# One copy of the split keys and values in DRAM, and duplicate rows made by the loads of the stacks

## The diff under test

Each part is stored to DRAM once instead of twice, in the order (r, j, part, g, token), so that the 4 groups of one row lie in one run of 4 KB. The loads read each such row twice, through a dimension with a step of zero, into two partitions of the stack. Because one such pattern holds only one part of v, the load of `v_stack` becomes two, one for each part, into every second partition (6 loads a batch instead of 5). The heads of `k_stack` are laid out by r and then g, so that a partition's 4 KB lie together in SBUF too, and the scores address them so.

```diff
-STORES, LOADS = NS, R + 1
+STORES, LOADS = NS, R + 2
...
-        split_dram = nc.dram_tensor("split_dram", (2, 2, G, R, DH, NS, T), F32, kind="Internal").ap()
+        split_dram = nc.dram_tensor("split_dram", (2, 2, R, DH, 2, G, T), F32, kind="Internal").ap()
...
-            kept = (slice(2 * lo, 2 * lo + 2), slice(lo, NS, 2))[w]
             rows = (kv_hi, kv_lo)[lo][p]
-            eng.dma_start(split_dram[p, w, :, :, :, kept].rearrange("g r j s n -> (g r j) s n"),
-                          rows[:, w, :].bitcast(F32).unsqueeze(1).to_broadcast([128, 2, T]))\
+            eng.dma_start(split_dram[p, w, :, :, lo].rearrange("r j g n -> g (r j) n"), rows[:, w, :].bitcast(F32))\
                 .then_inc(split_stored[p], 16)
...
-            eng.dma_start(v_stack[p][:, :, :].bitcast(F32),
-                          split_dram[p, 1].rearrange("g r j s n -> (r j s) g n")).then_inc(stack_loaded[p], 16)
+            for lo in range(2):
+                eng.dma_start(v_stack[p][lo:128:2, :, :].rearrange("p g n -> p (g n)").bitcast(F32),
+                              split_dram[p, 1, :, :, lo].rearrange("r j g n -> (r j) (g n)").unsqueeze(1)
+                              .to_broadcast([R * DH, 2, G * T])).then_inc(stack_loaded[p], 16)
...
-            eng.dma_start(k_stack[p][32 * r:32 * r + 32, r:H:R, :].bitcast(F32),
-                          split_dram[p, 0, :, r].rearrange("g j s n -> (j s) g n")).then_inc(stack_loaded[p], 16)
+            eng.dma_start(k_stack[p][32 * r:32 * r + 32, r * G:(r + 1) * G, :].rearrange("p g n -> p (g n)").bitcast(F32),
+                          split_dram[p, 0, r].rearrange("j s g n -> (j s) (g n)").unsqueeze(1)
+                          .to_broadcast([2 * DH, 2, G * T])).then_inc(stack_loaded[p], 16)
...
-                        k_rows, v_rows = k_stack[p][:, h, cols], v_stack[p][:, g, :]
+                        k_rows, v_rows = k_stack[p][:, h % R * G + g, cols], v_stack[p][:, g, :]
```

## The computation

```python
q = (x @ Wq + bq).reshape(b, h, dh, t)
k = (x @ Wk + bk).reshape(b, h, dh, t)
v = (x @ Wv + bv).reshape(b, h, dh, t)
attn = jnp.einsum('bhdt,bhds->bhts', k, v) * temperature
attn = jax.nn.softmax(attn, axis=-1)
out = jnp.einsum('bhdt,bhts->bhds', q, attn)
...
x = x + ga * attention(h)          # h = layernorm(x) * (1 + ca) + sa
x = x + gb * ffn(h)                # h = layernorm(x) * (1 + cb) + sb
```

## The kernel as it stood

| what | value |
|---|---|
| time, median of 3 runs | 134.9 us (132.86 to 135.07) |
| profiled execution, slowest core | 131.5 us; the cores 126.7 to 131.7 us |
| busy: VectorE, TensorE, ScalarE, GpSimd | 84%, 75%, 59%, 50% of the span |
| DMA | 9.74 MB in 9340 packets, 8680 of them under 2 KB |
| HBM read, written | 5.89 MB, 3.68 MB |
| one store of a split part | 256 KB, 2.7 us (hi) or 3.1 us (lo) from issue to landing |
| one load of v_stack | 512 KB, 4.3 us |
| one load of k_stack | 128 KB, 4.5 us |

### Its profile

How to read it: one execution, slowest core, us unless ns; L and a number is a source line. 1 busy time by engine, 2 the same in 40 slices (tenths; PEclk the granted TensorE clock), 3 DMA queues, 4 the chain that set the end, 5 groups by cost and what they waited for, 6 DMA issues and landing times.

```text
span 131.5 us, 2864 instructions; the slowest of 8 cores (126.7 to 131.7 us)
## 1 busy us (share of the span) xinstructions
PE 99.2 (75%) x619; PEld 64.9 (49%) x619; DVE 109.8 (84%) x256; ACT 77.5 (59%) x296; POOL 66.3 (50%) x102
## 2 busy tenths in 40 slices
PE   4932999758879799859998569994886448798271
PEld 4922847536558354534455434552434227566260
DVE  1989689999875859898779999899999999597901
ACT  0330116899994999999899898897421202122020
POOL 6866407964820200487214056447579697394500
PEclk9997579985556999995999999999689975799985
DMA  2980000272918839272930000000000100100101
GB/s 52 214 250 0 2 0 0 82 243 55 260 47 272 284 73 254 47 231 94 252 68 0 0 5 5 0 0 0 0 2 7 40 0 0 36 4 2 40 0 40
DMA packets 9340, 9.74 MB, mean 74 GB/s; under 512 B 870, under 2 KB 8680, under 8 KB 9324
## 3 DMA queue, kind: packets, MB, share of 16 engines
q1 hardware_dynamic: 9036, 9.43, 25.9%
q10 hardware_dynamic: 288, 0.13, 0.3%
HBM read 5.89 MB, written 3.68 MB: 73 GB/s over the span
## 4 chain that ended last, share of the span: by engine, by line
PE 23%; ACT 23%; DVE 21%; issue 19%; POOL 7%; DMA 3%; DVEq 1%; SPq 0%; POOLq 0%; ACTq 0%
ACT probs L700 20%; PE score_ps L1275 5%; DVE neg_max L880 4%; PE bank L1334 4%; PE bank L1295 3%; DMA x_in<-x 3%; DVE xn L276 3%; PE bank L1412 2%; PE score_ps L1227 2%; PE score_ps L1412 2%; DVE h L1118 2%; PE bank L1316 1%; POOL hid_q L418 1%; POOL hid_q L399 1%; DVE hid_mag L851 1%
## 5 line engine op out<-in xcount | busy, mean ns | idle before, releaser
L700 ACT ACTIVATE probs<-score_ps,neg_max 128x256 f32<-128x256 f32 x128 | 59.0, 508 | 3.8 <-DVE neg_max L880 3.5
L880 DVE TENSOR_REDUCE neg_max<-score_ps 128x2 f32<-128x512 f32 x64 | 42.0, 678 | 5.0 <-PE score_ps L1275 5.0
L700 ACT ACTIVATION_READ_ACCUMULATOR probs<-score_ps,neg_max 128x1 f32 x128 | 30.8, 241 | 0.0
L1275 PE MATMUL score_ps<-v_stack,k_stack 128*128 128x256 f32 x96 | 23.3, 338 | 4.1 <-ACT probs L700 3.8
L1275 PEld LDWEIGHTS score_ps<-v_stack,k_stack 128*128 128x128 f32 x96 | 15.2, 201 | 16.7 <-issue 15.7
L1334 PE MATMUL bank<-probs,q_z 128*32 128x256 f32 x256 | 20.1, 408 | 3.2 <-DVE q_z L971 1.8
L1334 PEld LDWEIGHTS bank<-probs,q_z 128*32 128x32 f32 x256 | 6.2, 113 | 10.0 <-issue 6.8
L1275 PE MATMUL score_ps<-first_kv 32*128 32x256 f32 x32 | 8.6, 398 | 2.6 <-ACT probs L700 1.9
L740 ACT ACTIVATE hid_T<-bank 118x384 f32<-118x384 f32 x6 | 2.8, 490 | 11.9 <-PE bank L1399 11.7
L542 POOL TENSOR_TENSOR rstd<-var,minus_half 128x2 f32<-128x2 f32 x4 | 2.9, 735 | 12.2 <-DVE var L892 12.2
L1387 PE MATMUL bank<-wgu_T,h_T 128*128 128x352 f32 x12 | 5.7, 595 | 3.9 <-DVE silu_g L1029 3.9
(11 more groups left out here) (145 smaller groups left out, 208.3 us busy)
## 6 DMA issues: line engine op xcount, KB each, us to landing
split_dram<-kv_hi SPq DMA_DIRECT2D x6, 256.0 KB, 2.7
split_dram<-kv_lo SPq DMA_DIRECT2D x6, 256.0 KB, 3.1
v_stack<-split_dram SPq DMA_DIRECT2D x3, 512.0 KB, 4.3
k_stack<-split_dram SPq DMA_DIRECT2D x12, 128.0 KB, 4.5
mod_bc<-mod_dram SPq DMA_DIRECT2D x4, 256.0 KB, 4.1
x_in<-x SPq DMA_DIRECT2D x4, 128.0 KB, 3.5
out<-out_t SPq DMA_DIRECT2D x4, 128.0 KB, 1.7
w_ff<-w_ffn SPq DMA_DIRECT2D x2, 192.0 KB, 4.4
```

The costliest lines, as they stand in the source:

```text
L700: nc.scalar.activation(probs[p][:, h, a, :], score_ps[:, j % 4, a, :], ACT.Exp, bias=neg_max[:, p, n:n + 1], accum_out=row_sum[:, p, h, a: ...
L880: nc.vector.tensor_reduce(neg_max[:, b % 2, 2 * j:2 * j + 2 * heads], score_ps[:, banks, :, :].rearrange("p b a n -> p (b a) n"), AX.X, AL ...
L1275: done = nc.tensor.matmul(score_ps[:, j % 4, a, :], k_rows, v_rows, start=True, stop=True)
```

## On the chip

The kernel now needs 2.6% more time.

| what | before | after |
|---|---|---|
| time, median | 134.9 us | 137.17 us (136.97 to 138.05) |
| ratio of after to before | | 1.026, 95% interval 1.015 to 1.038 |
| profiled execution, slowest core | 131.5 us | 135.1 us (core 6); the cores 130.4 to 135.1 us |
| DMA | 9.74 MB, 9340 packets | 8.17 MB, 5404 packets |
| HBM written | 3.68 MB | 2.11 MB |

The change moved 1.57 MB less, in fewer packets, and the kernel became slower. Medians are over all runs of a kernel, while ratios compare only fast runs, those not slowed by a lower granted clock on a group of cores, so a ratio is not the quotient of the two medians (1.017 here).

The account below looks back on a forecast made before the run. The prediction took TensorE's wait for batch 1's stacks as the bound: stacks landing 0.9 us sooner, nothing added for batches 2 and 3, gave 134.9 - 0.9 = 134.0 us, range 131.8 to 135.4.

Parts of the forecast that it names:

- the last store was to land 1.0 us sooner: Batch 1's stack stores: 0.5 MB instead of 1 MB takes 1.0 us off the 3.8 us from last store's issue to first load.
- The prediction's rival: Stack loads: 4 KB packets spread badly over 16 DMA engines, loads take 2 us longer, 136.2 us; no chance of its own.
- The loads were a wash: Stack loads ahead of batch 1: one more issue of about 0.5 us against about 0.3 us gained by larger packets.
- the 0.9 us that it used: Batch 1's stacks land about 0.9 us sooner, so TensorE's wait of 1.25 us can shrink by 0.9.
- Batches 2 and 3 get their stacks well ahead of need: Stack loads of batches 2 and 3, issued at 47 and 61 us, come early enough that nothing is added there.
- The wait ahead of batch 1 was for the stacks: TensorE's 1.25 us idle before batch 1's first scores is a wait for the stacks, though the row names ScalarE's probs.

## Looking back

### Why the prediction was wrong

The prediction was 134.0 us, 0.9 us less than before; the change measured 137.17 us, 2.3 us more in the medians and 2.6% in the ratio.

**The main cause.** The change wrote each part of the split keys and values to DRAM as 4 groups of 32 rows, and the stores, whose slowest dimension in DRAM now had size 4 where it had been 128, ran on about a quarter of the DMA engines. The trace has a busy share of two tenths, at 57 to 98 GB/s in most slices, where the kernel before had 90% at 311 to 397 GB/s, and a packet took about 50 ns in both (50 and 53). The 0.5 MB of a batch took about 7 us, and the wait from the last store's issue to the first load grew from 3.8 to 5.6 us. With the same bytes written to 16 blocks instead of 4, the changed loads left as they were, the kernel took 133.2 us, 0.987 times the kernel before (0.974 to 1.001); with 4 blocks of adjacent rows, 137.4 us, 1.023 times (1.012 to 1.033); the change itself took 137.17 us, 1.026 times (1.015 to 1.038). The Trainium skill, in "DMA: Bandwidth & Descriptors", section "Why a DMA increments its semaphore by 16 and not by 1", states the rule: the number of engines is the largest one up to 16 that divides the slowest dimension, other than size 1, of both patterns. The traces agree: the engines' busy share during the stores was two tenths with size 4, four to five tenths with 8, and mostly seven to eight tenths with 16.

**The step that failed: the last store was to land 1.0 us sooner.** The prediction took the stores' 0.5 MB over the loads' 370 GB/s, which gave 1.4 us for the bytes, and came from 3.8 us between the last store's issue and the first load to 2.8 us. The diff turned the store's outermost size from 128 to 4, and the sum kept the rate of 16 engines. Measured over the cores, the gap was 5.6 us in the median: 1.8 us more and not 1.0 us less. With 16 blocks the gap was 2.8 us, as forecast. The forecast rate was not reached there, though: the stores moved mostly 168 to 250 GB/s, so that the 2.8 us came out is partly luck.

**The way to be slower was named, at the wrong transfer.** The prediction's rival was that pairs of 4 KB packets spread badly over the 16 engines, so that the loads take 2 us longer, at 136.2 us (its own 134.0 and 2 us give 136.0). Bad spread was the cause, but of the stores; that 136.2 lies near the measured time is chance. In the load patterns the slowest dimension has at least 16 entries, and each k_stack load landed in 3.2 us in the median on the page, where it took 4.5 us before.

**The loads were a wash: right in the time.** The prediction set one more issue of 0.5 us against a transfer 0.3 us faster (with the 1.0 us of the stores that makes 0.8 us, not the 0.9 us that it used). With the change's loads alone on the kernel before, the kernel took 133.9 us, 0.997 times the kernel before (0.992 to 1.002). Both terms were bigger than sized: six issues took 4.1 us against 2.3 for five, and the landings were about 1.0 us shorter (3.5 against 4.5 us for k_stack).

**"Batches 2 and 3 get their stacks well ahead of need": wrong for batch 2, already in the kernel before.** There the last stack load of batch 2 landed only 0.24 to 0.33 us ahead of its first scores on every core, as in batch 1, and TensorE had stood idle for a median of 0.4 us. So batch 2 had no slack, nothing that could absorb a delay of its stacks, and the prediction counted nothing for it. After, TensorE waited 1.8 to 3.1 us there. On core 6 the first scores came at 60.37 instead of 55.07 us: 2.4 us because batch 2's stores were issued that much later, 2.6 us because they were slow as well, and 0.3 us from the first load's issue on. Batch 3 had 2.5 us to spare before; after, it waited 0.2 to 0.34 us for its stacks on three cores, which is next to nothing.

**The wait ahead of batch 1 was for the stacks: right.** The prediction read TensorE's 1.25 us idle as such, though the row named ScalarE. When the stores became slower the wait grew to 2.5 to 3.1 us on all cores, and with stores to 16 blocks it fell to 1.0 us or less.

**What the idea was worth.** Stored once and spread over 8 blocks, the kernel took 133.0 us, 0.983 times the kernel before (0.976 to 0.990). A gain was there, and larger than the 0.7% that the prediction saw; with 16 blocks the interval (0.974 to 1.001) just reaches no gain. The spread of the stores cost about 3.5% on top of it: 1.023 against 0.987 between 4 and 16 blocks. Those kernels leave out the order of the rows; a store in the right order on more than 4 engines wasn't tried.

### What to carry to other kernels

Read the outermost size of both sides of every DMA that a change rewrites before pricing it by bytes: here a regrouping that put a dimension of 4 first cut the rate to a quarter, and half the bytes did not make up for it. A rate taken from a row holds only for a transfer with the same spread. And look at when each later stage's data lands against when it is used, not at when it is issued: a stage without slack takes the delay twice, once by its own transfer and once by the start that moved.

### What the runs showed that was not expected

- Fewer and larger packets did not shorten the issue on SyncE. One k_stack load took 324 ns to issue in the median before (32 rows of 4 pieces of 1 KB) and 560 to 584 ns with the zero step and runs of 4 KB; four of them took 2.7 us against 1.8. It goes with the loads' form: with these loads alone on the kernel before it was 552 to 569 ns. Which part of the pattern costs it wasn't tried.
- Eight blocks were enough. With them the stores moved at 131 to 188 GB/s in most slices and the first load went out 3.6 us after the last store's issue, 0.8 us later than with 16; the times, 133.0 and 133.2 us, can't be told apart. With 16 blocks the rate did not double again but was mostly 168 to 250 GB/s. An estimate from SyncE's rows gives a likely reason, which wasn't tested: two stores of 128 KB took 1.20 us to issue, which feeds the engines about 218 GB/s.
